# The recurrence's adjacency product: block-diagonal full-array matmuls replaced by quarter tiles, one PSUM bank for each batch of a pair

### What is the reference?

```python
# x: (128, 64, 256), adj: (64, 64) of 0 and 1, symmetric
h = jnp.maximum(_layernorm(x, axis=-1), 0.0)
x = x + _L0_gnn_ref(h, adj, ...)      # masked multi-head attention
h = jnp.maximum(_layernorm(x, axis=-1), 0.0)
x = x + _L1_gnn_ref(h, ..., adj)      # masked attention with a layer norm
h = jnp.maximum(_layernorm(x, axis=-1), 0.0)
x = x + _L2_gnn_ref(h, ..., adj)      # graph attention
h = jnp.maximum(_layernorm(x, axis=-1), 0.0)
x = x + _L3_gnn_ref(h, adj, adj, ...) # gated recurrence

def _L3_gnn_ref(x, in_mat, out_mat, w3_w, w3_b, u3_w, u3_b, w4_w, w4_b, w5_w, w5_b, u5_w, u5_b):
    h = x
    for _ in range(3):
        a_in = jnp.einsum('nm,bmd->bnd', in_mat, h)
        a_out = jnp.einsum('nm,bmd->bnd', out_mat, h)
        av = jnp.concatenate([a_in, a_out], axis=-1)
        z = jax.nn.sigmoid(_lin(av, w3_w, w3_b) + _lin(h, u3_w, u3_b))
        r = jax.nn.sigmoid(_lin(av, w4_w, w4_b) + _lin(h, u3_w, u3_b))
        hv = jnp.tanh(_lin(av, w5_w, w5_b) + _lin(r * h, u5_w, u5_b))
        h = (1.0 - z) * h + z * hv
    return h
```

### What does the change do?

The 128 x 128 product with the block-diagonal `adjT` becomes, for each tile t and each half m of the features, four products of 64 x 64 blocks: for each batch g of the pair (partitions g*64 on) and each half c of the 128 features. Batch g writes to bank g of `high`, the feature half c to partitions c*64 on; before, m chose the bank. Both signals of `agg_ready` are now given after the last t and m, for bank 0 and bank 1. The copies on ScalarE and VectorE read one bank for one batch of all tiles, and write it in runs of 64 columns to the same layout of `agg` as before. Two waits of TensorE become `wait_apart`, which waits for 1 first and then for the count.

```diff
--- before.py
+++ after.py
@@ -1065,9 +1065,11 @@
                     if s.graph_a is not None:
                         graph_high(s.graph_a)
                     if not s.last:
-                        for m in range(FT):
-                            act.wait_ge(agg_ready, n * FT + m + 1)
-                            act.activation(agg.hi[:, m, :], high[:, m, :], ACT.Copy).then_inc(agg_hi_ready, 1)
+                        for g in range(2):
+                            act.wait_ge(agg_ready, n * FT + g + 1)
+                            act.activation(agg.hi[:].rearrange("p m (t g q) -> p g m t q", t=CT, g=2)[:, g],
+                                           high[:, g, :].rearrange("p (m t q) -> p m t q", m=FT, t=CT), ACT.Copy)\
+                                .then_inc(agg_hi_ready, 1)
                     if not s.first:
                         for m in range(FT):
                             act.wait_ge(hv_ready, (n - 1) * FT + m + 1)
@@ -1238,9 +1240,11 @@
                     if s.graph_a is not None:
                         graph_low(s.graph_a)
                     if not s.last:
-                        for m in range(FT):
-                            dve.wait_ge(agg_hi_ready, n * FT + m + 1)
-                            dve.tensor_tensor(agg.lo[:, m, :], high[:, m, :], f32(agg.hi[:, m, :]),
+                        for g in range(2):
+                            dve.wait_ge(agg_hi_ready, n * FT + g + 1)
+                            dve.tensor_tensor(agg.lo[:].rearrange("p m (t g q) -> p g m t q", t=CT, g=2)[:, g],
+                                              high[:, g, :].rearrange("p (m t q) -> p m t q", m=FT, t=CT),
+                                              f32(agg.hi[:]).rearrange("p m (t g q) -> p g m t q", t=CT, g=2)[:, g],
                                               ALU.subtract).then_inc(agg_lo_ready, 1)
                     if s.stats is not None:
                         recurrence_stats(s.stats)
@@ -1402,19 +1406,25 @@
                             product(pe, ring[:, 2 + m, :], columns(wT["u3"], m), moving(hp[s.me])).then_inc(hu_ready, 1)
 
                         if s.step > 0:
-                            pe.wait_ge(tok_copied, (s.later - 1) * 2)
+                            wait_apart(pe, tok_copied, (s.later - 1) * 2)
                         if s.graph_a is not None:
                             if s.step == 0:
                                 pe.wait_ge(r_added, n * FT)
                             graph_rows(s.graph_a)
                         if not s.first:
-                            pe.wait_ge(z_added, n * FT)
+                            wait_apart(pe, z_added, n * FT)
                         rows = hn[s.me] if s.step == 0 else tok
-                        for m in range(FT):
-                            for t in range(CT):
-                                last = pe.matmul(high[:, m, t * P:(t + 1) * P], rows[:, t, m * P:(m + 1) * P],
-                                                 adjT[:], start=True, stop=True)
-                            last.then_inc(agg_ready, 1)
+                        for t in range(CT):
+                            for m in range(FT):
+                                for g in range(2):
+                                    own = slice(g * N, (g + 1) * N)
+                                    for c in range(2):
+                                        f = m * P + c * N
+                                        last = pe.matmul(
+                                            high[c * N:(c + 1) * N, g, (m * CT + t) * N:(m * CT + t + 1) * N],
+                                            rows[own, t, f:f + N], adjT[own, own], start=True, stop=True)
+                                    if t == CT - 1 and m == FT - 1:
+                                        last.then_inc(agg_ready, 1)
                     if not s.first:
                         pe.wait_ge(rh_lo_ready, n)
                         for m in range(FT):
```

### What does the profiler show before the change?

The page is one execution under the profiler, slowest core; times in us unless marked ns, Lnnn a source line. Parts: engine busy times, 40 slices in busy tenths (PEclk is TensorE's granted clock), DMA queues, the critical chain, the costliest instruction groups (busy, mean ns, idle before and its releaser), DMA issues.

```text
span 1610.9 us, 40474 instructions
## 1 busy us (share of the span) xinstructions
PE 1505.2 (93%) x16248; PEld 1300.0 (81%) x16248; DVE 1242.7 (77%) x2511; ACT 994.8 (62%) x1793; POOL 537.9 (33%) x624
## 2 busy tenths in 40 slices
PE   3999999999999982699999999999999999999997
PEld 3889899888888872488888888888888888888885
DVE  3777877888999985477877877777877877877666
ACT  3676677677777753456656656666666666666553
POOL 1676775767788884010100100100100101100000
PEclk9999999999999996799999999999999999999999
DMA  8200000012233243000000000000000000000000
GB/s 249 82 3 0 0 0 2 3 29 55 54 64 67 53 80 41 0 1 0 14 14 1 19 9 0 26 0 0 26 0 0 26 0 0 26 1 0 27 1 26
DMA packets 36920, 40.16 MB, mean 25 GB/s; under 512 B 12000, under 2 KB 31968, under 8 KB 36832
## 3 DMA queue, kind: packets, MB, share of 16 engines
q0 software_dynamic: 4608, 16.78, 5.5%
q1 hardware_dynamic: 32224, 22.13, 4.8%
HBM read 13.74 MB, written 8.39 MB: 14 GB/s over the span
## 4 chain that ended last, share of the span: by engine, by line
PE 43%; DVE 10%; ACT 6%; issue 2%; POOL 0%; DVEq 0%; ACTq 0%; POOLq 0%
PE scores L80 20%; PE ring L80 14%; PE scores L1415 3%; PE ring L1365 2%; DVE gr_rhp_lo L1235 2%; ACT gr_rhp_hi L1059 2%; ACT later_w L1052 1%; ACT later_w L1046 1%; DVE gr_hv L1223 1%; PE ring L1383 1%; DVE gr_hv L1221 1%; PE ring L1462 1%; DVE gr_r L1260 1%; ACT gr_hu L1056 1%; PE ring L1338 1%
## 5 line engine op out<-in xcount | busy, mean ns | idle before, releaser
L1235 DVE TENSOR_TENSOR gr_rhp_lo<-gr_r,gr_rhp_hi 128x1024 fp32r<-128x1024 f32 x48 | 58.8, 1225 | 156.2 <-ACT gr_rhp_hi L1059 156.2
L289 POOL TENSOR_TENSOR at_s<-at_s,at_mx 128x512 f32<-128x512 f32 x128 | 137.4, 1096 | 57.5 <-DVE at_mx L483 57.3
L80 PE MATMUL scores<-gr_agg_hi,gr_w_hi 128*128 128x512 f32 x384 | 154.9, 403 | 0.0
L80 PE MATMUL scores<-gr_agg_hi,gr_w_lo 128*128 128x512 f32 x384 | 150.8, 393 | 0.0
L80 PE MATMUL scores<-gr_agg_lo,gr_w_hi 128*128 128x512 f32 x384 | 149.5, 389 | 0.0
L295 POOL TENSOR_TENSOR at_s<-at_s,at_rtotal 128x512 f32<-128x512 f32 x128 | 129.6, 1043 | 34.0 <-DVE at_rtotal L489 33.7
L964 POOL TENSOR_TENSOR gr_r_var_eps<-gr_r_mean_var,gr_eps 128x4 f32<-128x4 f32 x16 | 8.2, 510 | 389.0 <-DVE gr_r_mean_var L1144 389.0
L370 ACT ACTIVATE at_s<-at_s 128x512 f32<-128x512 f32 x128 | 78.3, 644 | 71.9 <-POOL at_s L289 71.8
L478 DVE SCALAR_TENSOR_TENSOR at_s<-scores,at_mask 128x512 f32<-128x512 f32 x128 | 87.3, 682 | 42.3 <-PE scores L587 42.3
L1074 ACT ACTIVATE gr_hv<-scores,gr_bias 128x512 f32<-128x512 f32 x96 | 66.1, 689 | 82.6 <-PE scores L80 82.6
L1046 ACT ACTIVATE later_w<-ring 128x512 f32<-128x512 f32 x64 | 34.8, 596 | 116.9 <-PE ring L1383 116.9
(11 more groups left out here) (225 smaller groups left out, 5026.7 us busy)
## 6 DMA issues: line engine op xcount, KB each, us to landing
x<-at_beta_less_one POOLq DMA_DIRECT2D x16, 512.0 KB, 4.6
x<-at_o POOLq DMA_DIRECT2D x16, 512.0 KB, 6.6
out_x<-x SPq DMA_DIRECT2D x16, 512.0 KB, 2.9
x<-in_x SPq DMA_DIRECT2D x1, 6656.0 KB, 30.7
later_w<-in_L_gnn_w_w SPq DMA_DIRECT2D x3, 512.0 KB, 5.5
x<-in_x SPq DMA_DIRECT2D x1, 1024.0 KB, 10.3
at_stage<-in_L_gnn_w_qkv SPq DMA_DIRECT2D x3, 256.0 KB, 3.0
x<-in_x SPq DMA_DIRECT2D x1, 512.0 KB, 3.6
```

The source lines that it names most:

```text
L80: last = pe.matmul(out, s, m, start=(begins and n == 0), stop=(ends and n == len(terms) - 1))
L289: pool.tensor_tensor(sr, sr, mx[:, r, :].unsqueeze(2).to_broadcast([P, CT * 2, N]), ALU.subtract).then_inc(s_shifted, 1)
L1235: dve.tensor_tensor(rhp.lo[:], r[:], f32(rhp.hi[:]), ALU.subtract).then_inc(rh_lo_ready, 1)
```

### How fast was the old version?

| | |
|---|---|
| time, median of 3 (lowest, highest) | 1617.73 us (1613.55, 1622.5) |
| the profiled execution: its time, span | 1612.69 us, 1610.9 us |
| TensorE busy, matmuls | 1505.2 us (93%), 16248 |
| VectorE, ScalarE, GpSimd busy | 1242.7 us (77%), 994.8 us (62%), 537.9 us (33%) |
| between 700 and 1600 us (recurrence): TensorE busy | 890.79 of 900 us |
| granted TensorE clock, share of full speed | 0.98 |

### What was predicted before the run?

TensorE was taken as nearly always busy, its saving counting only where VectorE's low part of r·h does not hold the hv product. At most 8 us saved, less 1 to 2 us, made minus 6 us: 1611.5 us, range 1603 to 1620.

### Faster or slower?

The kernel needs nearly the same time, 0.3% less.

The changed kernel takes 1610.27 us (median of 20 runs, 1607.48 to 1613.38). The kernel before, run 20 times, takes 1614.09 us (1612.58 to 1622.5), less than the first three runs of it had shown. The ratio is 0.997 with a 95% interval of 0.9961 to 0.9979: 0.3% faster, small but clear of the noise.

A forecast was written before the change was run, and what follows sets the result against it.

The forecast's parts named there:

- The tiled product's time: Adjacency product on TensorE: 64 quarter-tile passes take 0.70 to 1.41 us, estimated 1.1 to 1.2 us with the tile form change.
- The saving of 0.6 us: Adjacency product in each half step: the tiled form saves 0.6 us against the full form's 1.79 us.
- Where the saving counts: Recurrence: 0.6 us is real in the 14 half steps with graph transposes, 8 us at most; 0 us in the others.
- The slack of 0.82 us: Half steps with graph transposes: the low part of r·h was done 0.82 us before the hv product would begin.
- What is given back: Each half step: two more waits and slightly later copies of the aggregate give back perhaps 1 to 2 us in all.
- The sum: Whole kernel: the saving less what is given back makes minus 6 us, 1611.5 us.
- Within 0.5%: Whole kernel: the time stays within 0.5% of the kernel before, chance 0.55.
- The way to slower: Adjacency product: dear rounds and form changes make it 2.1 us, 0.3 us more in about 30 half steps, 1627 us; slower 0.09.

The follow-up runs named there:

- run 20: Not a run's label but part of "run 20 times": the kernel before, unchanged, run 20 times, 1614.09 us.

### Why was the prediction right, and where its terms were off?

**The main cause.** The quarter tiles do the adjacency product in 0.61 us less (1.71 to 1.09 us, from its first start to that of the u5 product behind it, which makes hv). In 48 half steps that would be some 29 us. The kernel gained 3.8 us by the medians (ratio 0.997, 0.9961 to 0.9979), because in 33 half steps the u5 product waits for VectorE's low part of r·h and not for TensorE. What counts is the 14 half steps in which TensorE also transposes a graph chunk ahead of the product: quarter tiles there alone took the kernel from 1614.9 to 1607.94 us, 7.0 us (ratio 0.996, 0.9945 to 0.9975), no less than the whole change brings. Quarter tiles in the other 34 alone took it from 1614.56 to 1611.91 us, 2.7 us (0.9986, 0.9977 to 0.9995), and TensorE then stood idle for 25.3 us waiting for the low part. With the tiles everywhere some 3 us are given back, at the four returns of the recurrence's loop.

**The tiled product's time.** It was put between 0.70 us (a fixed 11 ns for each pass, taken from the attention's tiles of 64 columns, eight side by side) and 1.41 us (a round of four as dear as a round of eight), at 1.1 to 1.2 us with 0.1 us for the change of tile form. Measured: 1.09 us for 64 passes, and 0.09 us more ahead of them for the change of form, 1.18 us in all. That term was right, though as a middle between two bounds and not by a mechanism. The saving of 0.6 us was still too high, as the product before was taken for 1.79 us from the chain of waits, where a modelled end counts; by first starts it was 1.71 us. So 0.52 us were saved. The Trainium skill, TensorEngine Tiling, section Key Properties, says that changing the tiling mode drains the engine. The trace agrees in direction: from the last full-array matmul to the first quarter tile it is 0.32 us, where the next full-array one followed after 0.23 us.

**Where the saving counts.** The step "only the 14 half steps with the transposes, nothing in the others" held in the main: at k = 1 and 3 the stretch from the u3 product to the u5 product fell by 0.52 us, at k = 2 and 4 by nothing. 14 x 0.52 = 7.3 us came instead of 8. The slack of 0.82 us over the low part at k = 3 was misread, again from the chain's modelled end of the product: by first starts it was 0.58 us (u5 product at 1323.67 us, low part done at 1323.09 us). This cost nothing, but only just: the low part now ends 0.06 us ahead of the u5 product, and at k = 1, where it ends 0.43 us ahead, the stretch fell by the same 0.52 us. The other 34 half steps were not quite zero: about 0.1 us at k = 5 and at k = 0 came back behind the u5 product, 1.5 us in the timeline of the kernel with quarter tiles in these alone. At k = 5 it goes with a wait of TensorE's final transposes for the low part of h, 1.5 us in seven times before, that the view after no longer lists.

**What is given back.** The step named two more waits and later copies, 1 to 2 us. That step failed in its mechanism, though something was given back. The two waits alone left the kernel at 1614.72 against 1614.9 us (ratio 1.0, 0.9988 to 1.0011). The later copies held TensorE up in one half step of 48, the very first, where its wait for the low part of the aggregate grew from 0.54 to 0.98 us; the kernel with new product, new copies and both waits in the 14 half steps gained its full 7.0 us. What gives back is the loop over groups, of six half steps (k = 0 to 5) in a pass. With 908 matmuls in a pass where there were 620, instructions are fetched in each of its passes (110 packets in all for 64), and at each of the four returns the stretch ahead of the first u3 matmul is 0.5 to 0.7 us longer, with 0.1 us more behind it: about 3 us. That the fetches cause the stall is inferred: both are there with 908 matmuls in a pass, with the old order of ScalarE and with the new, and neither with 620, 716 or 812.

The Trainium skill, Runtime: NRT & Kernel Launch, section Instruction fetch mechanics, gives TensorE 128 KiB for 2048 instructions, refilled in blocks of 256, and says that a taken branch whose target isn't held costs a stall. The packets are of that size (1.80 MB in 110, 16 KB each). An estimate from that page with two instructions for each matmul, weight load and product, puts 908 matmuls at 1816 instructions, 7.1 blocks, and 812 at 6.3, with waits and loop control left out; the limit in these runs fell between these two, though eight blocks would hold both by this count. The page also says that the memory is only two cache lines, and that a branch finds its target only in a window of two pages. The traces contradict this for TensorE: loops of 620 to 812 matmuls were repeated with hardly a fetch.

**The sum.** 6 us less were forecast. In the two timelines the recurrence is 5.1 us shorter, 5.0 us behind its first half step. Counted there too, the 14 half steps alone gave 6.8 us and the other 34 alone 1.5 us; less 3.0 us at the loop's returns that makes 5.3 us, and 0.3 us stay open. The medians differ by 3.8 us, the ratio of 0.997 makes 4.8 us, and its interval 3.4 to 6.3 us. That 1610.27 us lies only 1.2 us from the forecast 1611.5 us is in part luck: the kernel before is 3.6 us faster over 20 runs than over the three that the forecast started from, and this makes up for a gain that by the medians is some 2 us smaller than forecast. "Within 0.5%" was the likeliest outcome and came.

**The way to slower** wanted the tiled product at 2.1 us; it took 1.09 us.

### What carries over to other kernels?

Before making an engine's work shorter, look at the second arrival at the instruction behind it, one iteration at a time: the slack there caps the gain, and it is read between first starts and not between modelled ends (0.58 and not 0.82 us here). Once the cap was moved, with ScalarE's high part of r·h ahead of its copy of the u3 product, the same tiles were worth 8.0 us (1607.42 to 1599.45, four runs each) instead of 3.8 us, in the timelines 7.5 us instead of 5.0. Where only some iterations have that slack, the many-instruction form is wanted only there: 14 of 48 half steps gave 0.996 with 3 more packets of instructions, all 48 gave 0.997 with 46 more. Count what a finer tiling adds to a loop's body: here, somewhere between 812 and 908 matmuls in a pass, every pass began to fetch its instructions again, and the return stalled.

### What did the runs show of the hardware?

- 64 x 64 tiles in fp32 with 64 columns, four side by side: 64 passes in 1.09 us to the next product's start, 68 ns for a round of four. From the second round on their starts are 58 ns apart; the rest lies at the two ends. 64 x 32 tiles, eight side by side: 128 passes in 1.41 us, 88 ns for a round of eight, in the same kernel. The full array takes 1.71 us for 16 passes of 128 columns, 107 ns each.
- TensorE's loop body of 812 matmuls (with as many weight loads) ran without fetching in each pass; at 908 it fetched 9 packets of 16 KB in each pass, and the return stalled for 0.5 to 0.7 us.
- An added wait for a semaphore that is long past, twice in each half step on TensorE, cost nothing that 12 runs could show (1.0, 0.9988 to 1.0011).
